# Gated recurrence on one core: the high-part copy moved ahead of the low part, and two matmuls moved with it

**Profile.** How to read it: one execution, slowest core, us unless ns; L and a number is a source line. 1 busy time by engine, 2 the same in 40 slices (tenths; PEclk the granted TensorE clock), 3 DMA queues, 4 the chain that set the end, 5 groups by cost and what they waited for, 6 DMA issues and landing times.

```text
span 892.7 us, 51482 instructions
## 1 busy us (share of the span) xinstructions
PE 799.5 (90%) x20806; PEld 718.6 (80%) x20806; DVE 528.1 (59%) x2720; ACT 383.9 (43%) x2185; POOL 235.2 (26%) x1047
## 2 busy tenths in 40 slices
PE   3999999999999999999999999999999999999997
PEld 2888888888888888888888888888888888888887
DVE  5565655655656556556555555566555555565565
ACT  3444444444444444444444444444444444444443
POOL 3222222222222222222222222222222222222222
PEclk9555555555555555555555555555555555555555
DMA  2000000000000000000000000000000000000000
GB/s 92 3 12 12 12 12 0 12 12 12 12 12 0 12 12 12 12 0 12 12 12 12 12 0 12 12 12 12 6 6 12 12 12 12 0 12 12 12 6 6
DMA packets 10231, 10.26 MB, mean 11 GB/s; under 512 B 1264, under 2 KB 9712, under 8 KB 10224
## 3 DMA queue, kind: packets, MB, share of 16 engines
q1 hardware_dynamic: 9936, 10.10, 3.6%
q10 hardware_dynamic: 288, 0.07, 0.0%
HBM read 5.97 MB, written 4.19 MB: 11 GB/s over the span
## 4 chain that ended last, share of the span: by engine, by line
PE 62%; DVE 16%; ACT 15%; issue 5%; DMA 1%; SPq 0%; POOL 0%; ACTq 0%; POOLq 0%; DVEq 0%
PE bank_r L487 29%; PE bank_z L487 18%; DVE highs L389 15%; PE bank_c L499 14%; ACT bank_mix L294 10%; ACT bank_mix L298 5%; DMA wi<-w_input 1%; DVE wi L374 0%; DVE tops L330 0%; PE bank_c L446 0%; PE bank_z L446 0%; PE bank_r L446 0%; SPq L186 0%; ACT wi L273 0%; SPq L177 0%
## 5 line engine op out<-in xcount | busy, mean ns | idle before, releaser
L487 PEld LDWEIGHTS bank_r<-highs,ws 128*128 128x128 f16 x4096 | 148.3, 105 | 155.4 <-DVE highs L389 155.4
L384 DVE TENSOR_TENSOR_SCAN bank_memory<-reset_row,bank_c 128x48 f32<-128x48 f32 x512 | 134.4, 263 | 217.3 <-ACT reset_row L290 217.3
L487 PE MATMUL bank_r<-highs,ws 128*128 128x8 f16 x4096 | 191.7, 170 | 75.0 <-DVE highs L389 36.3
L245 POOL TENSOR_TENSOR unscaled<-carry,shrink 128x16 f32<-128x16 f32 x512 | 114.1, 223 | 547.5 <-DVE carry L391 547.5
L316 ACT ACTIVATE carry<-carry 128x16 f32<-128x16 f32 x512 | 116.5, 228 | 206.4 <-DVE carry L391 200.8
L389 DVE TENSOR_TENSOR_SCAN highs<-bank_mix,carry 128x48 f16<-128x48 f32 x512 | 131.8, 257 | 120.0 <-ACT bank_mix L298 120.0
L487 PE MATMUL bank_z<-highs,ws 128*128 128x8 f16 x4096 | 181.6, 168 | 0.0
L290 ACT ACTIVATE reset_row<-bank_r 128x16 f32<-128x16 f32 x512 | 98.3, 192 | 160.2 <-PE bank_r L487 160.2
L487 PEld LDWEIGHTS bank_z<-highs,ws 128*128 128x128 f16 x4096 | 148.8, 104 | 0.0
L499 PE MATMUL bank_c<-pairs,ws 128*128 128x16 f16 x2048 | 143.8, 191 | 0.0
L294 ACT ACTIVATE bank_mix<-bank_z 128x16 f32<-128x16 f32 x512 | 86.0, 168 | 126.9 <-PE bank_z L487 126.9
(11 more groups left out here) (73 smaller groups left out, 817.3 us busy)
## 6 DMA issues: line engine op xcount, KB each, us to landing
X<-x SPq DMA_DIRECT2D x33, 128.0 KB, 2.1
y<-X SPq DMA_DIRECT2D x32, 128.0 KB, 1.7
ws<-w_state SPq DMA_DIRECT2D x2, 384.0 KB, 3.7
wi<-w_input SPq DMA_DIRECT2D x2, 384.0 KB, 6.0
bias<-bias ACTq DMA_DIRECT2D x1, 64.0 KB, 4.2
h_sb<-h ACTq DMA_DIRECT2D x1, 8.0 KB, 3.6
```

Of the source, the lines that this page charges most:

```text
L245: nc.gpsimd.tensor_tensor(unscaled[:, new, :], state(new), state_shrink.broadcast_to([P, G]), ALU.mult).then_inc(unscaled_ready, 1)
L384: nc.vector.tensor_tensor_scan(memory, reset_row[:, :], memory_sums(par, sg), 0.0, ALU.mult, ALU.add).then_inc(memory_ready, 1)
L487: last = nc.tensor.matmul(step_sums(gate, par, sg, o), weights(ws, part, kc, gate, o), half_columns(half, q, kc), start=False, stop=True, ...
```

**Timings so far.**

| what | value |
|---|---|
| measured time, median of 3 (lowest, highest) | 895.28 us (894.56, 895.36) |
| the profiled execution's own time; its span | 894.82 us; 892.7 us |
| busy: PE, DVE, ACT, POOL | 90%, 59%, 43%, 26% |
| granted TensorE clock, mean of the core | 0.513 |
| full scan `carry` (L391) in the step shown below | starts 406.82, takes 0.23 us |
| R's low-part matmuls on PE in that step | start 407.32, last 0.27 us |
| reset sigmoid (L290) in that step | starts 407.63, takes 0.19 us |
| high scan `highs` (L389) in that step, and in the next | starts 406.65, and 408.35 |

**Task.**

```python
# x (8, 512, 256), h0 (8, 256), float32
xT = jnp.swapaxes(x, 0, 1)
def step(h, x_t):
    fused = sigmoid(concatenate([x_t, h], -1) @ w_W + w_b)      # w_W (512, 512)
    hidden_state, output_state = jnp.split(fused, 2, axis=-1)
    memory_state = x_t @ wx_W + wx_b + hidden_state * (h @ wh_W + wh_b)
    h_new = output_state * h + (1.0 - output_state) * jnp.tanh(memory_state)
    return (h_new, h_new)
_, hs = jax.lax.scan(step, h0, xT)
return x + jnp.swapaxes(hs, 0, 1)
```

**Patch.** On VectorE the copy of the high part is issued after the full scan but ahead of the low part, and waits for `high_ready` where the low part waits for `carry_ready`. The semaphore `pair_ready` goes, since the low part is now the later one. On TensorE two of the four matmuls with the low weights of Z (output tile 0) move ahead of the wait for `low_ready`.

```diff
             dve.wait_ge(high_ready, 1)
+            nc.vector.tensor_copy(pairs[:, 0, 0, :], high(0))
             nc.vector.tensor_tensor(low(0), state(0), high(0), ALU.subtract).then_inc(low_ready, 1)
-            nc.vector.tensor_copy(pairs[:, 0, 0, :], high(0)).then_inc(pair_ready, 1)
...
+                    dve.wait_ge(high_ready, t + (s + 2))
+                    nc.vector.tensor_copy(pairs[:, new, 0, :], high(new))
                     dve.wait_ge(carry_ready, t + (s + 2))
                     nc.vector.tensor_tensor(low(new), state(new), high(new), ALU.subtract).then_inc(low_ready, 1)
-                    nc.vector.tensor_copy(pairs[:, new, 0, :], high(new)).then_inc(pair_ready, 1)
...
-                    def state_products(gate, part, half):
-                        for o in range(KC):
+                    def state_products(gate, part, half, tiles=range(KC)):
+                        for o in tiles:
...
                     state_products(R, 1, high)
                     state_products(R, 0, high)
                     hidden_products(1, 1)
+                    state_products(Z, 1, high, [0])
                     pe.wait_ge(low_ready, t + (s + 1))
                     state_products(R, 0, low).then_inc(reset_summed, 1)
-                    pe.wait_ge(pair_ready, t + (s + 1))
                     hidden_products(0, 2).then_inc(memory_operands, 1)
-                    state_products(Z, 1, high)
+                    state_products(Z, 1, high, [1])
                     state_products(Z, 0, high)
                     state_products(Z, 0, low).then_inc(update_summed, 1)
```

More of the change, by code:

```diff
@@ L124, in gated_recurrence @@
         low_ready = sem("low_ready")
-        pair_ready = sem("pair_ready")
         reset_summed = sem("reset_summed")
```

**Estimate beforehand.** Each of 512 steps is bound by low part, R's low matmuls, reset sigmoid, memory scan, tanh. Plus 0.02, minus 0.02 at best, plus 0 to 0.02: likeliest plus 0.01 us a step, 5 us; 900 us, range 889 to 912.

**Effect.** Run time went up by 0.75%.

The changed kernel takes 901.58 us (median of 6 runs, 901.27 to 901.79) and the kernel before 894.80 us beside it (6 runs); the ratio is 1.0075, 95% interval 1.0065 to 1.0086. That is 6.78 us, and divided by 512 steps 13.2 ns a step.

A forecast was written before the change was run, and what follows sets the result against it.

The forecast's parts named there:

- The size: On TensorE: waits about 0.03 us for the low part; 14 matmuls at 26 ns take 0.365 us, overrunning that wait.
- the first term: On TensorE: two more matmuls ahead issue R's low matmuls at about 407.33 instead of 407.31, plus 0.02 us a step.
- the two others: R's low matmuls spread over 0.25 us instead of 0.27, minus 0.02 at best; VectorE's low part starts 0 to 0.02 later.
- 0.17 as estimated: On VectorE: the copy can start about 0.17 us behind the full scan's start and wants 0.09 to 0.12 us of issue.
- The strongest way to the other side: On ScalarE: Z's sigmoid really holds the tanh, so time falls to about 890 us; faster in all 0.24.
- The second way: On TensorE: R's low matmuls go out unstalled, end 0.01 us earlier; about 890 us; faster in all 0.24.

**Why the prediction was right.**

The prediction was 900 us with slower as the likeliest outcome; the time was 901.58 us, 6.78 us above the kernel before.

**The main cause** is the two matmuls that were put ahead of the low part of the state. With them alone, VectorE's order left as it was, the kernel takes 901.44 us; with the move on VectorE alone it takes 894.64 us, against 894.53 us for the kernel before. They stand ahead of the matmuls that multiply the low part for the reset gate R (R's low matmuls), and the way from those through the reset sigmoid and the memory scan to the tanh sets the end of each of the 512 steps.

**The size** was said to be a wait that is filled and then overrun: TensorE waited for the low part, and matmuls at 26 ns each fit into that wait until it is used up. The runs draw this bend:

| matmuls ahead of the low part | us | against one fewer, ns a step and matmul |
|---|---|---|
| 12 (VectorE's move alone) | 894.64 | |
| 13 | 894.74 | 0 |
| 14 (the change) | 901.58 | 13.4 |
| 16 | 928.73 | 26.5 |

Extended back at 26.5 ns a matmul, the line meets the flat part at 13.5: the wait in the kernel before was worth about 1.5 matmuls, 40 ns a step. The idle time of TensorE gives nearly the same by another way. Before, the weight loads waited 155.4 us in all for the next high part, after 188.9 us. The 33.5 us more are 65 ns a step; 13.5 ns of them are the longer step (span 899.6 for 892.7 us), so 52 ns of waits within the step are gone. The kernel with VectorE's move alone lost 13.5 ns of waits, those for the pair; the low part's is the rest, 38 ns. Two matmuls at 26.5 are 53 ns, and less 38 that makes 15 ns, where 13.2 was measured.

The trace shows the wait directly too. In the kernel before, R's first low weight load starts 63.3 ns after the load ahead of it, where loads without a wait start 26.7 ns apart, and the four loads then spread over 83.2 ns instead of 80.0: 36.6 and 3.2 make 39.8 ns. With 14 matmuls ahead both are gone.

The Trainium skill ("TensorE: Matmul & The Clock Gate", Back-to-back issue gap) gives an issue floor of about 25 ns for matmuls of up to 64 columns, in its table for the fast clock. These have 8 or 16 columns at a granted clock of 0.5, that is 1.2 GHz, and the 26.5 ns measured here lie beside that floor. That doesn't show what sets the 26.5 ns: each of these matmuls has a weight load of its own, and no run here takes the two apart. Nor does the time tell the two clock levels apart: of the six executions of the changed kernel, two have a granted clock of 1.0 on record and took 901.27 and 901.79 us, like the four with 0.51.

**Each term in turn.** The prediction put R's low matmuls 0.02 us later at issue; their first weight load moved by 17 ns (666.0 to 683.3 ns after the start of the high scan, mean of 510 steps). It expected up to 0.02 us back because the group spreads over 0.25 us on TensorE when nothing was waited for, and over 0.27 behind a wait. It does, but that isn't time won at the end: behind the wait the first matmul is shown starting 4 ns after its weight load, without it 25 ns after. The weight loads of the group, from first to last, took 80.0 instead of 83.2 ns, so only 3 ns came back. It allowed the low part 0 to 0.02 us of delay from the copy ahead of it; that was 0, for the low part starts 438 to 439 ns after the high scan in both kernels. So the first term was right to 3 ns, and the two others were too large by up to 17 and up to 20 ns, one with a minus and one with a plus. The sum of plus 0.01 us a step, 5 us in all, came out as 0.013 and 6.8 us. The direction and the cause were worked out rightly; that the size came so near is in part luck, since these two errors offset each other.

The copy fitted because it started 0.14 to 0.15 us behind the start of the full scan, not 0.17 as estimated, and the low part followed it 0.12 us later. By then the full scan had been over for 0.03 us, about as long as in the kernel before when its low part started, so the copy held nothing up.

**The strongest way to the other side** was that the tanh is held by Z's sigmoid just ahead of it, for the two fell together in the kernel before. That is ruled out. With VectorE's move alone Z's sigmoid starts 14 ns earlier after the high scan and with 13 matmuls ahead 40 ns earlier (1404.8 and 1378.6 for 1418.5), and the tanh stays where it was (1499.3 and 1499.0 for 1499.3, means of 510 steps); in the whole change Z's sigmoid starts at 1.37 instead of 1.42 us after the high scan, and the tanh at 1.51 instead of 1.50. The tanh keeps 0.03 to 0.04 us behind the end of the memory scan in every kernel run here. The Trainium skill ("Perfetto Trace Analysis", DVE / Act Engine Instruction) says that the reported duration ends when the engine pushes its semaphore update, and that the spreading of the update comes behind it; the gap of 0.03 to 0.04 us agrees with that.

The second way, R's low matmuls unstalled and 0.01 us earlier, would have needed exactly enough matmuls to fill the wait. With 13 the time is 894.74 us: some 13 ns of waiting are left, the last of R's low weight loads starts 748.2 ns after the high scan for 749.3 before, and nothing is gained. A fuller queue can't make R's low matmuls start before the low part exists; only an earlier low part could.

**Where the gain of the change went.** It does remove 52 ns of waiting from TensorE's stream in each step. Z's sums are ready that much earlier after the high scan, and TensorE then waits that much longer for the next high part, and 13 ns more as the step is longer. Neither is on the way that ends the step.

**What to carry to other kernels.**

Work put into a wait is free only up to the length of the wait, and each instruction beyond it costs its full issue time on whatever stands behind it: measure the wait in units of that work (here 1.5 matmuls of 26.5 ns) and stop below it. Even where it is free, it gains only if the engine's later results are what ends the step; here a filled wait (13 ahead) gave 894.74 us against 894.64 us. When two ways to an instruction end together in a trace, move one of them alone and see whether the instruction follows.

**What the runs showed that was not expected.**

The durations of matmuls mislead about a short wait. Behind the wait for the low part the first matmul takes 190 ns and otherwise 168, and the group of four spreads over 0.27 instead of 0.25 us, which looks like 0.02 us lost behind the wait. But the long matmul also starts earlier against its weight load, 4 ns behind it (666.0 and 670.2) for 25 ns (683.3 and 708.3). By the starts of the weight loads the wait cost 39.8 ns, 36.6 of them in the gap itself. The bend in the times gives 40. Starts of weight loads read to the nanosecond would have given the 13 ns a step in advance: two matmuls at 26.7 are 53.3, less 39.8 makes 13.5.

The same copy on VectorE took 203 ns behind the low part (median, 512 times) and 149 ns ahead of it. The cause was not looked for; it changed no time, as the move on VectorE alone shows.

The chain that ended last misled about Z. The traces before and after the change both give Z's sigmoid 10% of the span and Z's matmuls 18%. The line of the changed kernel:

```profile
PE bank_r L487 27%; PE bank_z L487 18%; DVE highs L388 15%; PE bank_c L499 14%; ACT bank_mix L293 10%; ACT bank_mix L297 9%; DMA wi<-w_input 1%; DVE wi L373 0%; DVE tops L329 0%; PE bank_c L446 0%; PE bank_z L446 0%; PE bank_r L446 0%; SPq L185 0%; ACT wi L272 0%; SPq L176 0%
```

The tanh starts (407.82) while Z's sigmoid is still under way (407.68 to 407.85), so the chain goes back to the instruction before it on ScalarE. With 16 matmuls ahead, where Z's sigmoid ends 0.04 us before the tanh, the chain names the way through R:

```profile
PE bank_r L487 27%; DVE bank_memory L383 15%; DVE highs L388 15%; ACT reset_row L289 11%; ACT bank_mix L297 10%; PE bank_c L499 6%; PE bank_z L487 6%; DMA wi<-w_input 1%; DVE wi L373 0%; DVE tops L329 0%; PE bank_c L446 0%; PE bank_r L446 0%; PE bank_z L446 0%; SPq L185 0%; ACT wi L272 0%
```

Where instructions of one engine overlap, a share of the chain doesn't prove that the line held anything up.
